# Place columns from a bf16 view and three slots of outgoing sums, in a two-layer relational GNN on one core

## The chip, the cores and the metric

The kernel runs on one core of a Trainium2 chip. The metric is the device time of one execution in microseconds; the kernel before takes 2361.72 us (median of 3 runs, 2359.91 to 2362.99). The engines are PE (matrix products), DVE (vector), ACT (scalar), POOL (here the issuer of indirect DMAs) and SP (here the issuer of plain DMAs). Each works through its own list of instructions in order and meets the others at semaphores.

## The reference, cut to what matters

```
h = relu(layernorm(x))                          # 50000 x 128
for l in range(2):
    m    = relu(h[src] + edge_attr)             # 50000 edges, dst sorted
    sums = segment_sum(m, type * n + dst)       # one row per (type, dst)
    mean = sums / max(count, 1)
    h    = sum over r of mean[r] @ w[l][r] + h @ root[l] + bias[l]
    h    = batchnorm(h);  after layer 0 also relu
out = x + h
```

## The kernel before, in words

The 50000 edges are cut into 394 tiles of 127 edges (and one that overlaps). A group `g` is four tiles, one from each of four streams: tile `t` belongs to stream `t // NG`, with `NG` = 99 groups. Each layer `l` is a loop over the 99 groups (the first and the second loop below), followed by a stage over all nodes.

In a loop a group passes these steps, each engine running its own iteration `i`:

- POOL gathers the rows `h[src]` of one tile by an indirect DMA (L838), some groups ahead of their use: 20 in the first loop, 9 in the second, falling to 8.
- DVE takes the statistics of the gathered rows (first loop, L1150), adds the edge rows (L1181), and builds for each edge a one-hot column scaled by 1/count, the type matrix `pm` (L1198, `columns`).
- PE turns the messages and sorts them by type with `pm` (`turn`, L1706, in two halves `h`), ACT copies them out (L1480), PE multiplies by the eight weights (`products`, L1739, in two halves `b`), ACT copies the products out (L1489, L1498).
- First loop only: PE computes with `place_column` (L1725) in which row of its tile each (type, dst) pair belongs: 8 products of a 128x128 piece of `pm` with one column of `ikey_t`, all f32, of which the profile records two passes each, so 16 per group. DVE rounds the result (`places_in`, L1212, L1214) and, in both loops, builds the matrix `sm` of equal places (`same_node`, L1224).
- PE sums over equal nodes (`node_sums`, L1775); ACT carries the first row on (L1511) and copies the sums into one of `OB` = 4 slots of `ob` (`sums_out`, L1520), after the DMAs that read the slot four groups ago have landed.
- The sums go to memory in two ways. Tiles in two spans (stream 0, groups 1 to 95; stream 1, groups 1 to 24) are written by SP as a window of 112 rows (`window_rows`, L720 to L725), at an address that SP loads from `first_i`. The others are scattered by POOL (L853): two tiles per group in groups 1 to 24, three from group 25. The scatter of a group's stream 2 waits for `tr_ps`, that is for the second half of `turn(g + 5)`.

In iteration `i` DVE does `group_stats(i+4)`, `edge_sum(i+3)`, `columns(i+3)`, `same_node(i-1)`, `places_in(i+1)`; PE does `products(i,0)`, `place_column(i+1)`, `turn(i+2,0)`, `products(i,1)`, `turn(i+2,1)`, `node_sums(i-1)`; ACT does `carry(i-1)`, `sums_out(i-2)`, and the copies.

SP's list for group `n` of the first loop is: edge rows of `n` (L701, after `edge_sum(n-4)`), the windows of group `n - LAG` with `LAG` = 10 (after their `sums_out` and after the windows of the group before have landed), then, for groups that have one (odd groups from 9, all groups from 22 to 95), the load of half a chunk of node rows of `x` for `group_stats(n)` (L740), and the store of an earlier half (L715). The waits for the windows thus stand ahead of the load of the half chunk.

Of the kernel before, what the change touches and what calls it, by code (L numbers as in the profile page):

```python
# [41 lines left out]
def gnn_kernel(nc, x, src, dst, edge_attr, edge_type, weight, root, bias, gamma, beta, out):  # L42
# [27 lines left out]
    NB = NTP // P  # L70
    NG = -(-NT // H)
# [4 lines left out]
    HB, XB, SM, OB = 20, 4, 2, 4  # L76
# [8 lines left out]
    MT, LAG = 3, 10  # L85
# [36 lines left out]
    WROWS = 112  # L122
    SPANS = ((1, NG - 4), (NG + 1, NG + 24))
    WIDE = [t for a, b in SPANS for t in range(a, b + 1)]
    WB = WIDE[-1] // P + 1
    assert all(a % NG > 0 and b % NG + 2 < NG and a // NG == b // NG for a, b in SPANS) and WROWS < P
# [5 lines left out]
    def in_window(g):  # L132

        return [t for t in tiles(g) if t in WIDE]

    def windows(gg):

        return sum(len(in_window(k % NG)) for k in range(gg + 1))
# [9 lines left out]
    with ctx:  # L148
# [54 lines left out]
        near_end = sb("near_end", [1, len(SPANS)])  # L203
        to_spare = sb("to_spare", [1, 1])
        first_i = sb("first_i", [1, WB * P], I32)

# [71 lines left out]
        src_t = early([P, NTP], U32)  # L278
        idx_t = early([P, NTP], U32)
        dst_t = early([P, NTP])  # L280
        ikey_t = early([P, NTP])
        inv_t = early([P, NTP])
# [10 lines left out]
        ob = early([P, OB, H, D])  # L293
        place_at = early([P, NG + 1, NH, H])
        place_i = early([P, NH, H], I32)
        early([P, 2 * P * H - (NG + 2) * NH * H - (RC - P) + W4 - NG * H])

        pm = mk_mem[:, 0:2 * H * RC].rearrange("p (s j c) -> p s j c", s=2, j=H)
        sm = mk_mem[:, 4 * H * RC:6 * H * RC].rearrange("p (s b j e) -> p s b j e", s=2, b=NH, j=H)
# [10 lines left out]
        tm_inv = ob[:, OB - 1, :, :]  # L310
# [357 lines left out]
        def _(sp):  # L668
# [49 lines left out]
            def window_rows(g, l):  # L718
                gg = l * NG + g
                for t in in_window(g):  # L720
                    sp.wait_ge(ob_ready, gg + 1)
                    if gg > 0:
                        wait(sp, wide_out, 16 * windows(gg - 1))
                    first = sp.value_load(first_i[0:1, t:t + 1], min_val=0, max_val=P * (F + WB * P - 1))
                    sp.dma_start(acc[l][bass.ds(first, WROWS), :], ob[1:1 + WROWS, gg % OB, t // NG, :]).then_inc(wide_out, 16)  # L725

# [211 lines left out]
        def _(dve):  # L938
# [24 lines left out]
            v.tensor_copy(src_t[:, :], ps_t[0][:, :]).then_inc(src_ready, 1)  # L963
# [8 lines left out]
            for k, (a, b) in enumerate(SPANS):  # L972
                if k > 0:
                    own.link(v.tensor_scalar(behind[:, :], t0, float(SPARE_ROW + P * a), None, ALU.is_ge))
                    own.link(v.tensor_tensor(is_wide[:, :], is_wide[:, :], behind[:, :], ALU.add))
                own.link(v.tensor_scalar(behind[:, :], t0, float(SPARE_ROW + P * b), None, ALU.is_gt))
                own.link(v.tensor_tensor(is_wide[:, :], is_wide[:, :], behind[:, :], ALU.subtract))
            own.link(v.scalar_tensor_tensor(over[:, :], over[:, :], -float(WROWS), is_wide[:, :], ALU.add, ALU.mult))
# [9 lines left out]
            for a, b in SPANS:  # L988
# [54 lines left out]
            for k, (a, b) in enumerate(SPANS):  # L1043
                end = (b // NG + 1) * NG
                own.link(v.tensor_tensor(near_end[:, k:k + 1], dst_t[0:1, end:end + 1], dst_t[0:1, b:b + 1], ALU.subtract))
                own.link(v.tensor_scalar(near_end[:, k:k + 1], near_end[:, k:k + 1], float(WROWS), None, ALU.is_lt))
# [6 lines left out]
            own.mark(v.tensor_scalar(spares, iota_f[0:1, 0:WB * P], float(P), float(SPARE_ROW), ALU.mult, ALU.add))  # L1053
# [5 lines left out]
            own.link(v.tensor_copy(idx_t[:, :], ps_y[0][:, :]))  # L1059
# [65 lines left out]
            def in_order(sorted_):  # L1125
# [5 lines left out]
                def counts_in():  # L1131
                    dve.wait_ge(inv_ps, 5)
                    own.link(v.tensor_copy(inv_t[:, :], ps_side[:, :]))
# [68 lines left out]
                def places_scaled():  # L1202

                    own.link(v.tensor_scalar(dst_t[:, 0:NT], inv_t[:, 0:NT], 1e-6, None, ALU.max))
                    own.link(v.reciprocal(dst_t[:, 0:NT], dst_t[:, 0:NT]))
                    v.tensor_tensor(ikey_t[:, 0:NT], ikey_t[:, 0:NT], dst_t[:, 0:NT], ALU.mult).then_inc(scaled_ready, 1)

                def places_in(g):
                    w = len(tiles(g))
                    dve.wait_ge(place_ps, g + 1)  # L1210
                    at = ps_side[:, 0:NH * H].rearrange("p (b j) -> p b j", b=NH)
                    own.link(v.tensor_scalar(place_i[:, :, 0:w], at[:, :, 0:w], 0.25, None, ALU.add))  # L1212
# [731 lines left out]
```

## Time and profile before

| what | value |
|---|---|
| median of 3 runs | 2361.72 us |
| the profiled execution, its own time | 2347.37 us |
| its span (first to last instruction) | 2345.3 us |
| PE, DVE, ACT, POOL busy | 1950.2, 1434.1, 1193.5, 1443.9 us |
| POOL's indirect DMAs | 394 gathers and 275 scatters in each loop |

The profile gives the busy time of each engine, the time that an engine sat idle ahead of an instruction and who released it, and the granted clock of PE as a fraction of 2.4 GHz. Times are in us from the first instruction. The first loop runs from about 101 us to 959 us; the second ends at about 2086 us. POOL shows 0.30 us of "issue" between two indirect DMAs that follow one another without a wait.

### The profile page before, as it was taken

How to read it: one execution, taken by the hardware profiler on the slowest of the kernel's cores; microseconds unless marked ns; L12 is line 12 of the kernel's file. 1: busy time of each engine (PE TensorE's matmuls, PEld its weight loads, DVE VectorE, ACT ScalarE, POOL GpSimd, SP SyncE). 2: the span in 40 equal slices, each digit the busy share in tenths (PEclk: the TensorE clock that was granted, in tenths of full speed). 3: DMA queues.
4: the chain of work that ended last, by engine and by line, in shares of the span. 5: the costliest groups of instructions: out<-in, count | busy, mean ns of one | idle time of the engine just before them, and what ended most of it. 6: DMA issues, size and time to landing. Idle time of an engine off the chain costs nothing. (4 is left out here: it accounts for less than half of the span.)

```text
span 2345.3 us, 58410 instructions
## 1 busy us (share of the span) xinstructions
PE 1950.2 (83%) x22268; PEld 1623.0 (69%) x22268; DVE 1434.1 (61%) x4328; ACT 1193.5 (51%) x2472; POOL 1443.9 (62%) x1377
## 2 busy tenths in 40 slices
PE   2499999999998889799788887787778787769866
PEld 1288888888777767799676675666556566659855
DVE  8766777777776565488765554444444444528554
ACT  0166777877776665344244443343333343424565
POOL 6746777777777775200377777777777777741000
PEclk8599999999999999899898999988998889979966
DMA  8724555555554553799633333333323333259799
GB/s 325 304 83 130 148 158 162 157 153 157 148 152 137 155 159 92 283 418 417 222 111 110 110 107 96 97 93 98 89 83 97 88 99 90 68 198 329 243 416 402
DMA packets 260695, 409.54 MB, mean 175 GB/s; under 512 B 38627, under 2 KB 170334, under 8 KB 260412
## 3 DMA queue, kind: packets, MB, share of 16 engines
q1 hardware_dynamic: 192566, 225.92, 29.2%
q0 software_dynamic: 46192, 99.84, 14.7%
q10 hardware_dynamic: 21654, 79.99, 8.4%
q8 instruction: 181, 2.97, 0.5%
q14 instruction: 102, 0.84, 0.1%
HBM read 255.41 MB, written 150.19 MB: 173 GB/s over the span
## 5 line engine op out<-in xcount | busy, mean ns | idle before, releaser
L853 POOL DMA_INDIRECT acc<-arena x550 | 583.9, 1062 | 223.6 <-issue 160.6
L1775 PE MATMUL ps_o<-arena 128*128 128x128 f32 x3152 | 458.9, 306 | 217.8 <-DVE arena L1224 215.2
L1775 PEld LDWEIGHTS ps_o<-arena 128*128 128x128 f32 x3152 | 420.8, 215 | 305.6 <-DVE arena L1224 298.5
L838 POOL DMA_INDIRECT arena<-h_rows,arena x394 | 438.9, 1114 | 301.0 <-DMA h_rows<-chunk_mem 181.2
L838 POOL DMA_INDIRECT arena<-in_x_dram,arena x394 | 403.4, 1024 | 125.5 <-issue 119.7
L1706 PE MATMUL ps_t<-arena 128*128 128x256 f32 x1576 | 453.2, 411 | 12.1 <-DVE arena L1198 8.1
L1198 DVE TENSOR_SCALAR arena<-arena 128x256 f32<-128x256 f32 x788 | 273.9, 410 | 128.3 <-PE ps_o L1725 128.1
L1184 DVE TENSOR_TENSOR arena<-arena,bn_b 128x512 f32<-128x512 f32 (+1 forms) x99 | 69.7, 704 | 448.7 <-DMA arena<-h_rows,arena 448.7
L1706 PEld LDWEIGHTS ps_t<-arena 128*128 128x128 f32 x1576 | 274.7, 194 | 96.2 <-issue 69.5
L1511 ACT ACTIVATE arena<-ps_o 1x512 f32<-1x512 f32 (+1 forms) x196 | 113.2, 577 | 423.7 <-PE ps_o L1775 423.6
L1480 ACT ACTIVATE arena<-ps_t 128x512 f32<-128x512 f32 x396 | 233.2, 589 | 179.7 <-PE ps_t L1706 179.5
L1224 DVE TENSOR_TENSOR arena<-arena 128x512 f32<-128x512 f32 (+1 forms) x396 | 254.2, 683 | 8.9 <-PE ps_o L1775 8.8
L1739 PE MATMUL ps_y<-arena 128*32 128x128 f32 x6304 | 228.1, 289 | 0.0
L1739 PE MATMUL ps_s<-arena 128*32 128x128 f32 x6304 | 219.2, 281 | 0.0
L1739 PEld LDWEIGHTS ps_y<-arena 128*32 128x32 f32 x6304 | 171.1, 115 | 49.1 <-issue 39.0
L1725 PEld LDWEIGHTS ps_o<-arena 128*128 128x128 f32 x1576 | 185.0, 193 | 21.4 <-issue 20.6
L1725 PE MATMUL ps_o<-arena 128*128 128x1 f32 x1576 | 193.4, 253 | 1.1 <-DVEq L1213 1.1
L1739 PEld LDWEIGHTS ps_s<-arena 128*32 128x32 f32 x6304 | 165.0, 112 | 39.6 <-issue 27.9
L1460 ACT ACTIVATE arena<-arena,nmr,rstd 128x128 f32<-128x128 f32 x394 | 162.3, 484 | 41.3 <-DVE nmr L1170 37.1
L1520 ACT ACTIVATE arena<-ps_o 128x512 f32<-128x512 f32 (+1 forms) x198 | 113.1, 571 | 59.0 <-issue 54.8
L1150 DVE BATCH_NORM_STATS2 st<-arena 128x6 f32<-128x128 f32 x394 | 86.0, 281 | 64.3 <-DMA arena<-in_x_dram,arena 61.7
L1569 ACT ACTIVATE ht<-ps_t 128x512 f32<-128x512 f32 x98 | 52.9, 592 | 85.6 <-PE ps_t L1834 85.6
(281 smaller groups left out, 2399.8 us busy)
## 6 DMA issues: line engine op xcount, KB each, us to landing
arena<-in_edge_attr_dram SPq DMA_DIRECT2D x190, 256.0 KB
chunk_mem<-acc SPq DMA_DIRECT2D x55, 512.0 KB, 8.4
acc<-arena ACTq DMA_DIRECT2D x28, 896.0 KB, 24.0
arena<-in_x_dram SPq DMA_DIRECT2D x45, 512.0 KB, 9.7
arena<-acc SPq DMA_DIRECT2D x43, 512.0 KB, 12.4
chunk_mem<-hn_rows SPq DMA_DIRECT2D x41, 512.0 KB, 12.7
out_dram<-arena ACTq DMA_DIRECT2D x38, 512.0 KB, 9.0
acc<-arena SPq DMA_DIRECT2D x238, 56.0 KB
```

Of the source, the lines that this page charges most:

```text
L838: pool.indirect_dma_start(out=hb[:, hb_slot(gg), t // NG, :], out_offset=None, in_=(x, h1_tab)[l], in_offset=at(src_t[:, t:t + 1])).then_i ...
L853: pool.indirect_dma_start(out=acc[l], out_offset=at(idx_t[:, t:t + 1]), in_=ob[:, gg % OB, t // NG, :], in_offset=None, **how).then_inc(co ...
L1198: ins = v.tensor_scalar(pm[:, gg % 2, j, :], iota_f[:, :], slot_t[:, t:t + 1], inv_t[:, t:t + 1], ALU.is_equal, ALU.mult)
L1224: ins = v.tensor_tensor(sm[:, gg % SM, b, 0:w, :], iota_f[:, 0:P].unsqueeze(1).to_broadcast([P, w, P]), place_at[:, g, b, 0:w].unsqueeze(2 ...
L1460: ins = a_.activation(row, row, ACT.Relu, scale=rstd[:, g % 2, j:j + 1], bias=nmr[:, g % 2, j:j + 1])
L1480: a_.activation(mt_at(gg)[:, a:b, :].rearrange("p j c -> p (j c)"), ps_t[h][:, 0:(b - a) * RC], ACT.Relu).then_inc(m_ready, 1)
L1511: a_.activation(to, ps_sum[0:1, 0:w * D], ACT.Copy).then_inc(carried, 1)
L1520: a_.activation(ob[:, gg % OB, 0:w, :].rearrange("p w d -> p (w d)"), ps_sum[:, 0:w * D], ACT.Copy).then_inc(ob_ready, 1)
L1706: last = te.matmul(ps_t[h][:, (j - a) * RC:(j - a + 1) * RC], hb[:, hb_slot(gg), j, :], pm[:, gg % 2, j, :], start=True, stop=True)
L1725: last = te.matmul(ps_side[:, k:k + 1], pm[:, g % 2, j, b * P:(b + 1) * P], ikey_t[:, t:t + 1], start=True, stop=True)
L1739: last = te.matmul(product_bank(gg, b)[q * CAP:(q + 1) * CAP, j * D:(j + 1) * D], mt_at(gg)[:, j, r * CAP:(r + 1) * CAP], w_sb[l][:, r * D ...
L1775: last = te.matmul(ps_sum[:, c], sm[:, gg % SM, b, j, :], yb[:, gg % 2, b, j, :], start=b == 0, stop=b == NH - 1)
```

## The change

The place is computed from the upper 16 bits of each f32 of `pm` (a bf16 view with a stride of two), and the scaled place `ikey_t` is split into two bf16 parts that lie beside one another (`place_b`, in the memory of `dst_t`), so that each of the 8 products takes one bf16 weight and two bf16 columns. DVE adds the two columns up again (`place_mid`). The outgoing sums get `OB` = 3 slots instead of 4, each with room for two further tiles, which the spans as set here never use (`further(g)` is empty in every group, since `WROWS` is 112 for each tile). `LAG` goes from 10 to 7. `products(i,1)` waits for `ob_ready`, that is for `sums_out(i-2)`, in place of `second_half(i-2)`. The first window of each span also waits until the scatters of the group before it have landed. Several tables are cut from 512 to 400 columns and moved.

```
-    HB, XB, SM, OB = 20, 4, 2, 4
+    HB, XB, SM, OB = 20, 4, 2, 3
...
-    MT, LAG = 3, 10
+    MT, LAG = 3, 7
...
-        place_at = early([P, NG + 1, NH, H])
+        place_at = early([P, (NG + 1) * NH * (H + FURTHER) // 2]).bitcast(BF16).rearrange("p (g b j) -> p g b j", g=NG + 1, b=NH)
+        place_b = dst_t[:, 0:NT].bitcast(BF16).rearrange("p (t k) -> p t k", k=2)
...
                     sp.wait_ge(ob_ready, gg + 1)
                     if gg > 0:
                         wait(sp, wide_out, 16 * windows(gg - 1))
+                    if t - 1 not in WIDE:
+                        sp.wait_ge(scat_out[(gg - 1) % OB], 16 * tiles_done(gg - 1, OB))
...
-                    own.link(v.tensor_scalar(dst_t[:, 0:NT], inv_t[:, 0:NT], 1e-6, None, ALU.max))
+                    own.link(v.tensor_scalar(dst_t[:, 0:NT], inv_t[:, 0:NT].bitcast(BF16)[:, 1:2 * NT:2], 1e-6, None, ALU.max))
                     own.link(v.reciprocal(dst_t[:, 0:NT], dst_t[:, 0:NT]))
-                    v.tensor_tensor(ikey_t[:, 0:NT], ikey_t[:, 0:NT], dst_t[:, 0:NT], ALU.mult).then_inc(scaled_ready, 1)
+                    own.link(v.tensor_tensor(ikey_t[:, 0:NT], ikey_t[:, 0:NT], dst_t[:, 0:NT], ALU.mult))
+                    own.link(v.tensor_copy(place_b[:, :, 0], ikey_t[:, 0:NT]))
+                    v.tensor_tensor(place_b[:, :, 1], ikey_t[:, 0:NT], place_b[:, :, 0], ALU.subtract).then_inc(scaled_ready, 1)
...
-                    own.link(v.tensor_scalar(place_i[:, :, 0:w], at[:, :, 0:w], 0.25, None, ALU.add))
+                    own.link(v.tensor_copy(place_mid[:, :, 0:w], at[:, :, 0:w, 1]))
+                    own.link(v.scalar_tensor_tensor(place_i[:, :, 0:w], at[:, :, 0:w, 0], 0.25, place_mid[:, :, 0:w], ALU.add, ALU.add))
...
-                    last = te.matmul(ps_side[:, k:k + 1], pm[:, g % 2, j, b * P:(b + 1) * P], ikey_t[:, t:t + 1], start=True, stop=True)
+                    top = pm[:, g % 2, j, b * P:(b + 1) * P].bitcast(BF16)[:, 1:2 * P:2]
+                    last = te.matmul(ps_side[:, 2 * k:2 * k + 2], top, place_b[:, t, :], start=True, stop=True)
...
-                    wait(pe, (yb_ready, yb1_ready)[b], gg - 1)
+                    wait(pe, (yb_ready, ob_ready)[b], gg - 1)
```

In the setup DVE gets a handful of further one-column instructions (`width`), one after the other.

On PE the instructions of one iteration of the first loop stand like this before (`ps_o1` is the bank of the places, `ps_t0` and `ps_t1` those of the two halves of `turn`, `ps_s0` and `ps_s1` those of the products):

```order
L1739 MATMUL ps_s0<-arena 32x128 [waits yb_ready,m_ready]
L1739 MATMUL ps_s0<-arena 32x128 x15
L1725 MATMUL ps_o1<-arena 128x1 [waits cnt_got,cidx_ready]
L1725 MATMUL ps_o1<-arena 128x1 x7
L1706 MATMUL ps_t0<-arena 128x256 [waits m_ready,keyb_read,t_ready]
L1706 MATMUL ps_t0<-arena 128x256
L1739 MATMUL ps_s1<-arena 32x128 [waits yb1_ready]
L1739 MATMUL ps_s1<-arena 32x128 x15
L1706 MATMUL ps_t1<-arena 128x256 [waits m_ready]
L1706 MATMUL ps_t1<-arena 128x256
```

and now, at the same place:

```order
L1777 MATMUL ps_s0<-arena 32x128 [waits yb_ready,m_ready]
L1777 MATMUL ps_s0<-arena 32x128 x15
L1763 MATMUL ps_o1<-arena 128x2 [waits cnt_got,cidx_ready]
L1763 MATMUL ps_o1<-arena 128x2 x7
L1743 MATMUL ps_t0<-arena 128x256 [waits m_ready,keyb_read,t_ready]
L1743 MATMUL ps_t0<-arena 128x256
L1777 MATMUL ps_s1<-arena 32x128 [waits ob_ready]
L1777 MATMUL ps_s1<-arena 32x128 x15
L1743 MATMUL ps_t1<-arena 128x256 [waits m_ready]
L1743 MATMUL ps_t1<-arena 128x256
```

The order is the same; the place columns have two columns instead of one, and the second half of the products waits for `ob_ready`.

On SP, at the start of the first loop before, behind the edge rows of group 4 (L701 edge rows, L740 half chunk, L724 and L725 one window each, here those of group 1):

```order
L701 DMA arena<-in_edge_attr_dram 128x4x128 [waits t_ready] x5
L740 DMA spare<-in_x_dram 128x512
L701 DMA arena<-in_edge_attr_dram 128x4x128 [waits t_ready] x2
L724 TENSOR_LOAD first_i [waits ob_ready]
L724 ISA x2
L725 ISA
L725 DMA acc<-arena 112x128
```

and now (L714 edge rows, L739 and L741 one window each, L759 half chunk):

```order
L714 DMA arena<-in_edge_attr_dram 128x4x128 [waits t_ready] x4
L739 TENSOR_LOAD arena [waits scat_out0,ob_ready]
...
L714 DMA arena<-in_edge_attr_dram 128x4x128 [waits t_ready]
L739 TENSOR_LOAD arena [waits wide_out,ob_ready]
L739 ISA x2
L741 ISA
L741 DMA acc<-arena 112x128
L739 TENSOR_LOAD arena [waits wide_out,ob_ready]
...
L759 DMA spare<-in_x_dram 128x512
```

The first load of a half chunk (group 9) stood ahead of every window; now it stands behind the four windows of groups 1 and 2, the first of which also wait for the scatters of group 0.

## Rows read from the trace of the kernel before

**Rows 1.** Stretches A:B, length, busy us (instructions) of PE PEld DVE ACT POOL, PEclk, DMA.

```profile
136.74:331.66 194.92, 194.75 (x2546) 162.31 (x2546) 143.65 (x618) 139.78 (x329) 132.17 (x129) 1.00 0.47 134
331.66:880.00 548.34, 512.63 (x6614) 427.86 (x6613) 394.92 (x1783) 400.13 (x956) 423.00 (x412) 0.98 0.53 154
880.00:959.00 79.00, 69.74 (x886) 59.60 (x885) 33.02 (x122) 41.12 (x91) 47.93 (x49) 0.98 0.36 117
1200.00:2000.00 800.00, 640.89 (x7683) 505.41 (x7681) 387.03 (x761) 328.18 (x591) 626.60 (x570) 0.90 0.34 97
```

**Rows 2.** POOL's waits at 136 to 332 and 880 to 960: us, times, longest.

```profile
POOL acc L853 <- PE ps_t L1706: 27.5, 14, 8.6
...
POOL acc L853 <- PE ps_t L1706: 18.0, 5, 4.9
```

**Rows 3.** Timeline, one iteration: start, us, engine, line, count [idle before, releaser].

```profile
501.06 0.69 DVE L1181 TENSOR_TENSOR arena<-arena 128x512 f32<-128x512 f32 x1
501.24 1.95 PE L1725 MATMUL ps_o<-arena 128*128 128x1 f32 x16
501.55 0.57 ACT L1520 ACTIVATE arena<-ps_o 128x512 f32<-128x512 f32 x1
503.05 1.11 PE L1706 MATMUL ps_t<-arena 128*128 128x256 f32 x4
503.23 1.38 DVE L1198 TENSOR_SCALAR arena<-arena 128x256 f32<-128x256 f32 x4 [1.47 <-PE ps_o L1725]
504.84 1.29 DVE L1224 TENSOR_TENSOR arena<-arena 128x512 f32<-128x512 f32 x2
506.04 0.16 DVE L1212 TENSOR_SCALAR arena<-ps_o 128x8 int32<-128x8 f32 x1
506.18 2.05 PE L1775 MATMUL ps_o<-arena 128*128 128x128 f32 x16
506.35 0.17 DVE L1214 CAST arena<-arena 128x8 f32<-128x8 int32 x1
507.34 0.85 DVE L1155 BATCH_NORM_STATS2 st<-spare 128x6 f32<-128x128 f32 x4
509.17 1.95 PE L1725 MATMUL ps_o<-arena 128*128 128x1 f32 x16
```

**Rows 4.** Weight loads of a bf16 line (L1653) and of L1725: ns min/median/max.

```profile
L1653 PEld LDWEIGHTS ps_s<-arena x8: 95/105/151, 15.7 to 32.1; 128*128 128x128 bf16 x8
...
L1725 PEld LDWEIGHTS ps_o<-arena x1576: 186/192/334, 113.3 to 939.8; 128*128 128x128 f32 x197
```

**Rows 5.** POOL's timeline: the stream-2 scatters of groups 0, 3 and 23.

```profile
148.97 0.98 POOL L853 DMA_INDIRECT acc<-arena  x1 [8.64 <-PE ps_t L1706]
...
172.83 0.99 POOL L853 DMA_INDIRECT acc<-arena  x1 [0.30 <-issue]
...
331.66 1.00 POOL L853 DMA_INDIRECT acc<-arena  x1 [1.39 <-PE ps_t L1706]
```

**Rows 6.** Timeline: `sums_out(2)`, two windows on SP's queue, first use of a half chunk.

```profile
151.25 0.57 ACT L1520 ACTIVATE arena<-ps_o 128x512 f32<-128x512 f32 x1
152.49 1.48 SPq L725 DMA_DIRECT2D acc<-arena  x2
157.68 0.85 DVE L1155 BATCH_NORM_STATS2 st<-spare 128x6 f32<-128x128 f32 x4
```

**Rows 7.** The loads of half chunks (L740, 82 of them).

```profile
DMA to landing us min/median/max: 2.7/3.5/5.5
```

**Rows 8.** Timeline: last scatter of a group, and the `sums_out` that waits for its slot.

```profile
556.20 0.99 POOL L853 DMA_INDIRECT acc<-arena  x1 [0.30 <-issue]
...
559.87 0.60 ACT L1520 ACTIVATE arena<-ps_o 128x512 f32<-128x512 f32 x1 [2.65 <-issue]
```

**Rows 9.** POOL's timeline: last gather of the first loop, last wait for `turn`.

```profile
912.31 0.97 POOL L838 DMA_INDIRECT arena<-in_x_dram,arena  x1 [0.30 <-issue]
...
936.40 0.97 POOL L853 DMA_INDIRECT acc<-arena  x1 [2.93 <-PE ps_t L1706]
```

More of the change, by code:

```diff
@@ L70, in gnn_kernel @@
     NB = NTP // P
+    NTA = -(-NT // 8) * 8
     NG = -(-NT // H)
@@ L120, in tiles, with further @@
         return [s * NG + g for s in range(H) if s * NG + g < NT]
-    WROWS = 112
-    SPANS = ((1, NG - 4), (NG + 1, NG + 24))
-    WIDE = [t for a, b in SPANS for t in range(a, b + 1)]
+    SPANS = ((1, NG - 4, 112, 1), (NG + 1, NG + 24, 112, 1))
+    WIDE = [t for a, b, rows, n in SPANS for t in range(a, b + 1)]
+    WROWS = {t: rows for a, b, rows, n in SPANS for t in range(a, b + 1)}
     WB = WIDE[-1] // P + 1
-    assert all(a % NG > 0 and b % NG + 2 < NG and a // NG == b // NG for a, b in SPANS) and WROWS < P
+    FURTHER = 2
+    assert all(a % NG > 0 and b % NG + 2 < NG and a // NG == b // NG and rows < n * P for a, b, rows, n in SPANS)
+    def further(g):
+        return [t // NG for t in tiles(g) if t in WROWS and WROWS[t] >= P]
     def listed(g):
@@ L136, in windows @@
     def windows(gg):
-        return sum(len(in_window(k % NG)) for k in range(gg + 1))
+        return sum(len(in_window(k % NG)) + len(further(k % NG)) for k in range(gg + 1))
+    assert all(len(further(g)) <= FURTHER and (not further(g) or len(tiles(g)) == H) for g in range(NG))
+    assert all(further(g) == list(range(further(g)[0], further(g)[-1] + 1)) for g in range(NG) if further(g))
     ORDER = [(g, t) for g in range(NG) for t in tiles(g)]
@@ L987, in _ @@
             own.link(v.memset(behind[:, :], 1.0))
-            for a, b in SPANS:
+            for a, b, rows, n in SPANS:
                 own.link(v.scalar_tensor_tensor(behind[:, :], t0, float(SPARE_ROW + P * (b + 1)), behind[:, :],
@@ L1042, in _ @@
             dve.wait_ge(flag_ps, 1)
-            for k, (a, b) in enumerate(SPANS):
+            for k, (a, b, rows, n) in enumerate(SPANS):
                 end = (b // NG + 1) * NG
                 own.link(v.tensor_tensor(near_end[:, k:k + 1], dst_t[0:1, end:end + 1], dst_t[0:1, b:b + 1], ALU.subtract))
-                own.link(v.tensor_scalar(near_end[:, k:k + 1], near_end[:, k:k + 1], float(WROWS), None, ALU.is_lt))
+                own.link(v.tensor_scalar(near_end[:, k:k + 1], near_end[:, k:k + 1], float(rows), None, ALU.is_lt))
             own.link(v.tensor_copy(most[0:1, :], ps_s[0][0:1, 0:1]))
@@ L1052, in _ @@
             spares = srcf[0:1, :, :].rearrange("p b e -> p (b e)")[:, 0:WB * P]
-            own.mark(v.tensor_scalar(spares, iota_f[0:1, 0:WB * P], float(P), float(SPARE_ROW), ALU.mult, ALU.add))
+            for b in range(WB):
+                own.mark(v.tensor_scalar(spares[:, b * P:(b + 1) * P], iota_f[0:1, 0:P], float(P), float(SPARE_ROW + b * P * P), ALU.mult, ALU.add))
             own.join()
@@ L1419, in _ @@
                 slow.link(v.scalar_tensor_tensor(firsts, dst_t[:, :], -BIG, firsts, ALU.add, ALU.mult))
-                slow.link(v.tensor_scalar(idx_t[:, :], firsts, BIG, None, ALU.add))
+                slow.link(v.tensor_scalar(idx_t[:, :], firsts[:, 0:NTA], BIG, None, ALU.add))
                 slow.link(v.tensor_scalar(ikey_t[:, :], ikey_t[:, :], -1.0, float(P), ALU.mult, ALU.add))
@@ L1751, in products_any @@
                     wait(pe, yb_ready, gg - 1)
-                    wait(pe, yb1_ready, gg - 1)
+                    wait(pe, ob_ready, gg - 1)
                     for j, t in enumerate(tiles(g)):
@@ L1776, in node_sums @@
                                              start=b == 0, stop=b == NH - 1)
+                    if sorted_:
+                        for k, j in enumerate(further(g)):
+                            for b in range(NH):
+                                last = te.matmul(product_bank(gg, 1)[:, k * D:(k + 1) * D], sm[:, gg % SM, b, H + k, :], yb[:, gg % 2, b, j, :],
+                                                 start=b == 0, stop=b == NH - 1)
                     last.then_inc(o_ps, 1)
```

58 lines of the change are left out of this document (40 added, 18 removed).

## Prediction

> **What bounds the kernel now.** I read the busy times by stretch first, since the two loops have different limits, then POOL's waits, then one iteration in the timeline. POOL puts 0.30 us between two indirect DMAs. In the second loop it is busy 626.60 us with 570 instructions, and 570 x 0.30 = 171.0 us lie between them: 797.6 of 800 us [rows 1]. In the middle of the first loop it is 423.00 + 412 x 0.30 = 546.6 of 548.3 us. In both, POOL alone sets the pace, and what PE saves there is worth nothing. POOL has idle time in two stretches only. In the front of the first loop, groups 0 to 23, it has 194.92 - 132.17 - 129 x 0.30 = 24.1 us, and PE is busy for 194.75 of 194.92 us: here PE sets the pace. The wait list says the same: 14 waits for the second half of `turn`, 27.5 us with their gaps [rows 2]. At the end of the loop five such waits come to 18.0 us, 16.5 without the gaps. All that the change can give is in these 24 + 16 us, because the loop ends with POOL's last scatter and the node stage starts behind it. The part of the 24 that cannot go is most of the first wait, 8.64 us [rows 5]: `turn(5)` is two iterations behind the first sums.
>
> The iteration of the front takes 509.17 - 501.24 = 7.93 us on PE [rows 3].
>
> **The change part by part.**
>
> *Place columns on PE.* The 16 passes of L1725 start at 501.24 and the next product, L1706, at 503.05: 1.81 us, 0.113 us a pass. Now there are 8 passes. No row shows a bf16 product of two columns with a stride in its weights. Upper bound: a pass as long as an f32 one, 8 x 0.113 = 0.90 us. Lower bound: nothing but issue, near 0.2 us. The nearest row is the bf16 weight load of L1653, 95 ns at its shortest against 192 ns for L1725 [rows 4], so half a pass: 0.45 us, which I take. PE's iteration becomes 7.93 - 1.81 + 0.45 = 6.57 us (7.02 with the upper bound).
>
> *DVE.* It now waits 1.47 us per iteration for the place column (L1198). Without the wait its iteration is 6.46 us. The added `place_mid` copy is one more 8-element instruction with its wait; L1212 to L1214 is 0.31 us from start to start, so 6.77 us. So PE and DVE would allow about 6.8 us, below POOL's own pace in this stretch, (132.17 + 38.7) / 24 = 7.12 us a group.
>
> *LAG 7: what SP's queue now holds back.* Moved ahead by three groups are the windows, and behind them on SP stand the edge rows of the next group and, at once, the half chunk for `group_stats(n)` (L740). Before, the window of `n - 10` had long been ready. Now SP stands at the window of `n - 7`, whose `sums_out` runs in ACT's iteration `n - 5`, while DVE wants the half chunk at the start of its iteration `n - 4`. That makes a loop over two iterations: L1155 to the end of L1181 507.34 to 509.68 (L1181's start 501.06 plus 7.93 plus its 0.69), 2.34 us; L1198 to the end of L1224, 2.90; to L1775, 0.05; from L1775 to the end of the next `sums_out`, 506.18 to 510.05, 3.87 [rows 3]; from the end of a `sums_out` to SP's first window, 151.82 to 152.49, 0.67; two windows, 1.48 [rows 6]; the load to landing, 3.5 us at the median [rows 7]. Sum 14.8, so 7.4 us per iteration in the front, which is longer than POOL's 7.12. From group 25 there is one window (some 1.1 us less), 6.9 us per iteration, and POOL needs more than 8 there: covered.
>
> *The start.* The windows of group 1 now wait for the scatters of group 0, and the half chunk of group 9 stands behind them and behind those of group 2. The stream-2 scatter of group 0 was at 148.97; two iterations that are 1.2 us shorter give 146.6. The stream-3 scatter ends 3.6 us later (two pieces of 1.28 and one of 0.98), and lands 559.87 - 557.19 = 2.7 us after that [rows 8]: 152.9. Then 0.67 + 1.48 for the windows of group 1, about 2.7 for their landing (the shortest of rows 7; no row shows a window's own), 0.67 + 1.48 for those of group 2: 159.5 or so with a little overlap; with 3.5 us the half chunk is there at 163. DVE wanted it at 157.68 before [rows 6] and would want it at about 154. So DVE stands still for some 9 us, once. From 163 the steps are 2.34 + 2.90 + 0.05 to `node_sums(4)`, then 2.99 to the place column, 0.65 for it and its gap, 3.1 for the rest up to the second half of `turn(8)`: 175, when POOL can scatter stream 2 of group 3. Before it did so at 172.83 [rows 5]. The loss here, 2.2 us, holds the setup as well: five more one-column instructions at no more than 0.31 us each and two over 394 columns at no more than the 0.69 us of L1181, against shorter copies and three cheaper place columns before the first sums; I take these as even, within 1.5 us either way.
>
> *From group 3 to 23.* Before: 331.66 - 172.83 = 158.8 us for 20 groups, 7.94 each. Now 20 x 7.42 = 148.4. Gain 10.4, less 2.2: **8.2 us** by group 23. Its bounds: with a landing of 2.7 us the iteration is 7.0 and POOL's 7.12 holds, 14 us; if the first load were hidden too, 16.4; with 5.5 us, 8.4 per iteration, a loss of 12 us.
>
> *The end.* Each of the five waits hangs on a chain with a place column in it. The first two are shorter by 1.36 us each. The last three are in consecutive iterations behind the last gather (912.31, wait over at 936.40 [rows 9]), so the savings add up: 4.1 us. Sum **6.8 us**. Bounds: 0 if the three slots or the clock take it, 12 if the first two waits go wholly and the iterations shorten by DVE's wait too.
>
> *Three slots, and `ob_ready` ahead of the second half of the products.* `turn(g+5)`, second half, now stands behind `sums_out(g+1)`, which waits for the scatters of group `g - 2`; before it was `g - 4`. From the end of that group's last scatter: 2.7 us landing, 0.6 for L1520, some 2.2 for half the products and half the turn: 5.5 us. POOL reaches the stream-2 scatter of `g` one group and about two pieces later, 7.12 + 2.6 = 9.7 us in the front and over 11 afterwards. So POOL finds it done, by 4 us: 0.
>
> *The rest* (tables of 400 columns, `place_at` in bf16) lies beside POOL's work: 0.
>
> Sum 8.2 + 6.8 = **15.0 us**. Against the profile's own 2347.37 us that is 2332.4. The median of the runs lies 14.35 us above the profile, and I leave that as it is: 2361.72 - 15.0 = **2346.7 us**.
>
> **A rule of the Trainium skill against it.** PE's granted clock is 1.00 in the front at full load and 0.90 in the second loop, where PE is busy for 640.89 of 800 us [rows 1]; a PE with less to do gets the 1.2 GHz level more often. In the front PE would be busy for about 6.6 of 7.4 us, 89%; in the middle stretch it was 93% and the clock 0.98. I take the clock as kept; at 0.90 PE's iteration would be 7.3 us and still not the longest. The Trainium skill (TensorE: Matmul & The Clock Gate, Part 1, "What's actually happening") says that the slow level is the default and that activity lifts it, so that a relieved PE can lose part of what it was given. By that rule the end would suffer, where PE stands still between gathers: at half rate for half of it, 6.8 us shrink to 3.4 and the sum to 11.6, which is still inside the forecast's own span. The trace agrees in direction, by the 0.90.
>
> Another row speaks to POOL. Its instruction takes 132.17 / 129 = 1.02 us with DVE busy for 74% of the time, and 626.60 / 570 = 1.10 us with DVE at 48%. The Trainium skill (SBUF — State Buffer, "SBUF: two separate sides") holds that some vector instructions lock POOL out while it writes descriptors; a denser DVE would then stretch POOL's pieces. These rows show no growth with DVE's share, so I add nothing; if the 0.04 us over the shortest 0.98 grew with DVE's share by a fifth, it were 1 us.
>
> **Rivals.** (1) *The half chunk is not late*: landings near the shortest, or ACT earlier than in rows 3, since its copy waits for a PE that is done sooner. Then the front goes at POOL's pace and gives 14 to 17 us, the sum is 21 to 25, 2337 to 2341. For it: two small loads that share SP's queue with little else. Against: the order on SP leaves no way around the wait. (2) *SP's queue becomes the bound*: the same loop with a landing of 4.5 us or more gives 7.9 us and over, the front gains nothing and loses the start, the sum is 0 to +5 us, 2357 to 2362; from a landing of 5.8 us it is slower than before beyond doubt. For it: 5.5 us occurs. Against: the median of 82 loads is 3.5. (3) *Slower: POOL starved by three slots.* Place: the stream-2 scatter of every group in both loops. It decides once the chain of 5.5 us exceeds the 9.7 to 11 us that POOL is away, for example when a half-speed PE or a late scatter adds 5 us. Price: each 0.3 us per group over 198 groups is 59 us, so even a quarter of that makes the kernel slower: 2365 and up. Against it: POOL waits nowhere in 1200 to 2000 us, where PE runs at 0.90. (4) *Nothing*: the front's gain is used up by the start, and the end gives 3: 2355 to 2361.
>
> **How the numbers follow.** The forecast (2341 to 2352): 0.50. Rival 1: 0.20. Rival 2: 0.10. Rival 3: 0.10. Rival 4: 0.10. No change is within 0.2%, 4.7 us, the least that a measurement of this kernel tells apart: 2357 to 2366.4. Faster: 0.50 + 0.20 + 0.05 of rival 4 = 0.75. Same: most of rival 2, half of rival 4: 0.14. Slower: rival 3 and a rest of rival 2: 0.11. The range, 2331 to 2361, leaves out rival 3 and a little on either side, some 0.2.
>
> **What would show it.** In the profile after: L1763 in 8 passes of about 0.45 us per group; L1180, the first on a half chunk, waits at about 154 us for some 9 us on a DMA from SP, and again for a shorter time in odd groups up to 23; POOL's stream-2 scatter of group 3 near 175 us and of group 23 near 323; PE's iteration 7.4 us there; no waits of POOL in the second loop. Wrong would be a front at 7.1 us without DVE's wait (rival 1), or waits of POOL for `turn` in the middle of a loop (rival 3).

## The result and the profile after

The changed kernel takes 2351.0 us (median of 20 runs) against 2360.7 us for the kernel before in the same series: ratio 0.9961, 95% interval 0.995 to 0.9971, or 7 to 12 us less. In a second series, on another chip, it was 2336.2 against 2340.9 us, ratio 0.9975 (0.9961 to 0.9989). The forecast was 15.0 us less, 2346.7 us, with a range of 2331 to 2361. It came inside the range, with 9.7 us in the first series and 4.6 in the second.

The profiled executions are no measure of 10 us: that of the kernel before was 2347.37 us in a series with a median of 2360.7, and 2348.51 in another with 2343.9. So totals are compared by ratios of runs, and the profile is read for places. I took times in it from POOL's scatters, which come in the same order in every kernel here.

**By stage.** Start of the scatter named, in us; "join" is POOL's last scatter of the first loop (L881, now L900); the second loop runs from scatter 280 to scatter 550, counted from 0. Two profiles each, the second from a later run.

| | first scatter | group 3, stream 2 | group 23, stream 2 | join | second loop | span |
|---|---|---|---|---|---|---|
| before | 136.7 / 136.9 | 172.8 / 173.0 | 331.7 / 332.2 | 961.5 / 961.5 | 874.6 / 871.3 | 2345.3 / 2346.4 |
| after | 133.2 / 132.7 | 170.0 / 170.5 | 321.6 / 321.8 | 949.0 / 949.5 | 882.6 / 874.3 | 2344.9 / 2331.4 |

By the end of the first loop 12 us are won, in both profiles: 10 by group 23 and the rest behind it. The second loop wins nothing, and in one profile it lost 8.

The windows of the profile after, which answer to [rows 1] (length, busy us of PE, PEld, DVE, ACT, POOL, then PEclk, DMA share, GB/s):

```profile
133.21:321.55 188.34, 161.76 (x2342) 128.59 (x2340) 147.87 (x638) 138.57 (x325) 132.37 (x129) 0.95 0.45 131
321.55:869.00 547.45, 445.42 (x6105) 359.04 (x6105) 411.95 (x1832) 399.82 (x956) 423.09 (x409) 0.90 0.50 153
869.00:949.00 80.00, 63.96 (x834) 53.02 (x830) 38.30 (x148) 42.57 (x95) 51.05 (x52) 0.89 0.45 142
```

PE was busy for all of the front; now it is for 161.76 of 188.34 us. Its granted clock fell from 1.00 (2.4 GHz throughout) to 0.95 there and from 0.98 to 0.90 in the middle, both a mean over the two levels of 2.4 and 1.2 GHz; in the middle POOL waits nowhere for PE longer than its usual 0.3 us, after the 0.75 us ahead of group 23's own scatter. POOL's busy time is what it was, so what the front lost are POOL's waits. They answer to [rows 2]: POOL's waits at 136 to 332 and 880 to 960 us (total, times, longest):

```profile
POOL acc L872 <- PE ps_t L1743: 19.1, 8, 6.3
...
POOL acc L872 <- PE ps_t L1743: 12.6, 5, 3.0
```

One iteration in the front, to be read beside [rows 3] (start, us, engine, line):

```profile
138.42 0.35 PE L1763 MATMUL ps_o<-arena 128*128 128x2 bf16 x8
...
138.63 1.11 PE L1743 MATMUL ps_t<-arena 128*128 128x256 f32 x4
...
138.81 1.38 DVE L1223 TENSOR_SCALAR arena<-arena 128x256 f32<-128x256 f32 x4 [0.72 <-PE ps_o L1763]
...
144.73 0.35 PE L1763 MATMUL ps_o<-arena 128*128 128x2 bf16 x8
```

From the first place column to the next product are 0.21 us where it was 1.81; the iteration takes 144.73 - 138.42 = 6.31 us. It is one without a half chunk; before, those take 7.90 us (7.93 with one). DVE waits 0.72 us for the column where it waited 1.47.

The start of the windows, SP's queue and DVE's first half chunk:

```profile
147.95 1.54 SPq L741 DMA_DIRECT2D acc<-arena  x2
...
149.53 0.43 SPq L714 DMA_DIRECT2D arena<-in_edge_attr_dram  x1
...
151.54 1.46 SPq L741 DMA_DIRECT2D acc<-arena  x2
...
153.05 0.77 SPq L759 DMA_DIRECT2D spare<-in_x_dram  x1
...
156.41 0.87 DVE L1180 BATCH_NORM_STATS2 st<-spare 128x6 f32<-128x128 f32 x4 [6.71 <-DMA spare<-in_x_dram]
...
161.63 3.78 PE L1813 MATMUL ps_o<-arena 128*128 128x128 f32 x16 [6.99 <-DVE arena L1258]
```

The load of the half chunk stands behind the windows of groups 1 and 2, as the prediction said. DVE waits 6.71 us for it, and PE 6.99 us for DVE. POOL's scatters of stream 2 of groups 0, 3 and 23, as in [rows 5]:

```profile
142.09 0.98 POOL L872 DMA_INDIRECT acc<-arena  x1 [5.18 <-PE ps_t L1743]
...
170.04 0.99 POOL L872 DMA_INDIRECT acc<-arena  x1 [6.31 <-PE ps_t L1743]
...
321.55 1.47 POOL L872 DMA_INDIRECT acc<-arena  x1 [0.75 <-PE ps_t L1743]
```

The wait of 8.64 us at group 0 is 5.18 now, and the half chunk comes back as 6.31 us at group 3. Two groups of the page tell of the three slots: ACT's `sums_out` and PE's products now wait.

```profile
L1777 PE MATMUL ps_y<-arena 128*32 128x128 f32 x6304 | 229.2, 289 | 110.4 <-ACT arena L1557 110.2
...
L1557 ACT ACTIVATE arena<-ps_o 128x512 f32<-128x512 f32 (+1 forms) x198 | 116.3, 588 | 301.2 <-DMA acc<-arena 209.0
```

Before, ACT's idle time ahead of `sums_out` was 59.0 us:

```profile
L1520 ACT ACTIVATE arena<-ps_o 128x512 f32<-128x512 f32 (+1 forms) x198 | 113.1, 571 | 59.0 <-issue 54.8
```

None of the 301 us makes POOL wait in the second loop: there every gap of POOL's from 1200 to 2000 us is its usual 0.3.

### The profile page after: what moved, and what is told of

It is laid out like the page before. It is cut to its first block and busy times, and to the rows that moved or that the text cites. A ratio compares the mean times of both kernels' runs of the same rounds, so it can differ in the third digit from the quotient of the medians.

```text
span 2344.9 us, 56943 instructions
## 1 busy us (share of the span) xinstructions
PE 1828.8 (78%) x21480; PEld 1491.0 (64%) x21480; DVE 1463.0 (62%) x4434; ACT 1194.5 (51%) x2472; POOL 1456.8 (62%) x1377
## 5 line engine op out<-in xcount | busy, mean ns | idle before, releaser
L872 POOL DMA_INDIRECT acc<-arena x550 | 593.6, 1079 | 207.6 <-issue 157.0
L1813 PEld LDWEIGHTS ps_o<-arena 128*128 128x128 f32 x3152 | 414.6, 208 | 164.8 <-DVE arena L1258 136.2
L1813 PE MATMUL ps_o<-arena 128*128 128x128 f32 x3152 | 430.6, 294 | 98.4 <-DVE arena L1258 94.1
L1743 PE MATMUL ps_t<-arena 128*128 128x256 f32 x1576 | 492.9, 440 | 13.5 <-DVE arena L1223 7.7
L857 POOL DMA_INDIRECT arena<-in_x_dram,arena x394 | 409.1, 1038 | 125.4 <-issue 117.9
L1743 PEld LDWEIGHTS ps_t<-arena 128*128 128x128 f32 x1576 | 296.3, 209 | 109.9 <-issue 69.3
L1777 PE MATMUL ps_y<-arena 128*32 128x128 f32 x6304 | 229.2, 289 | 110.4 <-ACT arena L1557 110.2
L1777 PE MATMUL ps_s<-arena 128*32 128x128 f32 x6304 | 235.0, 294 | 49.6 <-ACT arena L1557 49.5
L1777 PEld LDWEIGHTS ps_y<-arena 128*32 128x32 f32 x6304 | 170.7, 115 | 161.6 <-ACT arena L1557 141.8
L1777 PEld LDWEIGHTS ps_s<-arena 128*32 128x32 f32 x6304 | 174.4, 117 | 93.6 <-ACT arena L1557 61.3
L1951 PE MATMUL ps_t<-ident,arena 128*128 128x128 f32 x304 | 65.2, 379 | 32.8 <-ACT arena L1659 27.8
L1532 ACT ACTIVATE arena<-ps_s 128x512 f32<-128x512 f32 (+1 forms) x99 | 58.1, 587 | 57.7 <-PE ps_s L1777 56.9
```

The costliest lines, as they stand in the source:

```text
L857: pool.indirect_dma_start(out=hb[:, hb_slot(gg), t // NG, :], out_offset=None, in_=(x, h1_tab)[l], in_offset=at(src_t[:, t:t + 1])).then_i ...
L872: pool.indirect_dma_start(out=acc[l], out_offset=at(idx_t[:, t:t + 1]), in_=ob[:, gg % OB, t // NG, :], in_offset=None, **how).then_inc(co ...
L1743: last = te.matmul(ps_t[h][:, (j - a) * RC:(j - a + 1) * RC], hb[:, hb_slot(gg), j, :], pm[:, gg % 2, j, :], start=True, stop=True)
L1777: last = te.matmul(product_bank(gg, b)[q * CAP:(q + 1) * CAP, j * D:(j + 1) * D], mt_at(gg)[:, j, r * CAP:(r + 1) * CAP], w_sb[l][:, r * D ...
L1813: last = te.matmul(ps_sum[:, c], sm[:, gg % SM, b, j, :], yb[:, gg % 2, b, j, :], start=b == 0, stop=b == NH - 1)
L1951: last = te.transpose(ps_t[q][:, j * D:(j + 1) * D], sums[:, a:a + D], ident[:, :])
```

## The experiments

All ran beside the kernel before; the ratios are to it. The theory is the prediction's: the front is held by half chunks that stand behind windows, the slots cost nothing, and in the second loop POOL sets the pace by itself. The rival is that slots and lag cost time of their own.

**e0, the changed kernel again.**

> The changed kernel once more, for a second profile and for a time beside the next three on one chip. If the places of gain are those of the first profile: POOL's scatter of stream 2 of group 3 near 170.0 us and of group 23 near 321.6, DVE's first wait for a half chunk (L1180) 6 to 7 us, the last scatter of the first loop some 12 us earlier than before. The second loop is open: in the first profile of the changed kernel POOL needed 8.1 us more than before from scatter 280 to scatter 550. If that belongs to the change, it shows here again (over 880 us); if it is spread between runs, anything from 870 to 885. Time 2351 within 3 us.

Measured: 2336.2 us, 0.9975 (0.9961 to 0.9989). 170.5, 321.8, a first wait of 6.77 us at L1180, join at 949.5: the first loop repeats within 0.5 us. The second loop took 874.3 us, so the 8 us of the first profile are spread between executions, not a fixed cost. The expected 2351 us were those of another chip; there the kernel before took 2360.7 us and here 2340.9, so only the ratios can be compared.

**e1, the place columns alone.** From the changed kernel (and the last edit in the products of the second path too); `FURTHER` only sizes buffers here. The smaller tables and the additions to the setup stay in.

```
-    HB, XB, SM, OB = 20, 4, 2, 3
+    HB, XB, SM, OB = 20, 4, 2, 4
...
-    MT, LAG = 3, 7
+    MT, LAG = 3, 10
...
-    FURTHER = 2
+    FURTHER = 0
...
-                    wait(pe, (yb_ready, ob_ready)[b], gg - 1)
+                    wait(pe, (yb_ready, yb1_ready)[b], gg - 1)
```

> The changed kernel with four slots and windows ten groups behind as before, and the second half of the products waiting as before: the bf16 place columns alone. Theory A, the front is held by half chunks that stand behind windows in SP's queue: no wait at L1180, PE's iteration 6.3 us, the stream-2 scatter of group 23 at 306 to 312 us in place of 321.6 (POOL's own pace of 7.12 us a group from 142.1), 2337 to 2342 us. Theory B, the front after the change goes at POOL's pace anyway: group 23 at 320 to 323, 2351 us. Theory C, the three slots are where part of the gain comes from: the stream-2 scatters wait for the turn again, 2354 or more.

Measured: 2324.3 us, 0.9923 (0.9908 to 0.9938), 16.6 us less than before and 12 less than e0 on the same chip. Theory A, with group 23 at 312.9, just over its 306 to 312. POOL's waits of e1 at 136 to 332 us, and its stream-2 scatter of group 23:

```profile
POOL acc L872 <- PE ps_t L1743: 5.2, 1, 5.2
```

```profile
312.85 1.00 POOL L872 DMA_INDIRECT acc<-arena  x1 [0.30 <-issue]
```

One wait is left, that of group 0, and there is none at L1180. All of the gain is in what e1 keeps, the place columns above all (no run takes the smaller tables apart from them); the slots, the lag and the later wait together take 12 of 16.6 us back. But of the 8.9 us ahead of e0 at group 23 only 5.4 are left at the join (944.1): from scatter 49 to 230 e1 needs 530.2 us where e0 needs 522.1, with no wait of POOL's. This made me look at the length of POOL's instructions (e6).

**e2, the load ahead of the windows.** From the changed kernel:

```
                     if l > 0 or n >= XB:
                         edge_rows(n, l)
-                    if n >= LAG:
-                        window_rows(n - LAG, l)
 
                     k = early_half(n)
...
+                    if n >= LAG:
+                        window_rows(n - LAG, l)
                     k = early_half(n - 5)
```

> The changed kernel with three slots, but SP issues the load of a half chunk ahead of the windows of its iteration, so that it stands behind windows eight groups back and not seven. Theory A: the loop of 14.8 us then goes over three iterations, 4.9 us each, and is no bound; the first wait at L1180 shrinks from 6.7 to about 3.5 us, the later ones are gone, the stream-2 scatter of group 23 comes at 308 to 314 us, 2339 to 2344 us. Theory B: as the changed kernel, 321.6 us and 2351. Theory C, the windows are now what is late (a load ahead of them delays the scatter that waits for them): POOL waits for windows, 2355 or more.

Measured: 2339.1 us, 0.9986 (0.9976 to 0.9997). The mechanism came as A said: the first wait at L1180 is 4.0 us, there is no other, group 23 is at 317.0 (317 and not 308 to 314). The time did not: the join is at 951.3, later than e0's 949.5. POOL waits for nothing longer than 0.3 us; from scatter 49 to 230 it needs 533.0 us, since its instructions are longer. A gain in the front was given back by the middle.

**e3 and e9, the slots alone, twice.** From the kernel before:

```
-    HB, XB, SM, OB = 20, 4, 2, 4
+    HB, XB, SM, OB = 20, 4, 2, 3
...
-    MT, LAG = 3, 10
+    MT, LAG = 3, 7
```

> The kernel before with three slots and windows seven groups behind, the place columns in f32 as before, and the second half of the products not behind the outgoing sums. Theory A, the slots bring nothing by themselves and cost the half chunk's wait: L1155 waits once for 3 to 6 us at about 154 us, PE's iteration stays at 7.9 us, the stream-2 scatter of group 23 comes at 332 to 337 us, 2361 to 2366 us. Theory B, the fewer slots give part of the gain: faster than before by 3 us or more.

> The kernel before with three slots and lag seven alone, once more. Its first runs were 11 us slower than before (1.0039), but its profile agreed with that of the kernel before within 2 us in every stage. Theory A, the cost is real and lies in the length of POOL's instructions, which the one profile did not show: ratio 1.002 to 1.005 again, and a second loop of 873 us or more. Theory B, it was a chance of that series: 0.999 to 1.002.

Measured: 1.0039 (1.0025 to 1.0052) and 1.0038 (1.0024 to 1.0052), some 9 us slower by either ratio, on two chips. The cost is real. In e3 the half chunk's wait is not one of 3 to 6 us but 14 short ones at 100 to 340 us, 10.0 us in all, which do not move POOL's scatters. The profiles don't hold the cost: group 23 at 332.8 and 332.5, join at 962.0 and 964.2, second loop 871.1 and 872.4, all within 3 us of before.

**b0, the kernel before again**, for its profile.

> The kernel before once more, for its profile: the three slots alone (e3) cost 11 us in the runs, and their profile has nothing beside it from the same time. Theory A, the cost lies in the second loop, where POOL sets the pace and its instructions become longer: from scatter 280 to scatter 550 the kernel before takes 860 to 865 us against 871.1 with three slots, and the front and the end of the first loop agree within 2 us. Theory B, the cost lies in the first loop: the scatter 275 comes 5 us or more earlier than the 961.96 of three slots.

Neither theory: 871.3 us in the second loop and the join at 961.5. Since the profiled execution of b0 was above its series' median and that of e3 below (2348.2 of 2352.1), single profiles can't place this cost. Where e3 loses stays open.

**e4, four slots with lag 7**, from e1:

```
-    MT, LAG = 3, 10
+    MT, LAG = 3, 7
```

> Four slots with the windows seven groups behind, and the second half of the products waiting as before; against the four slots with ten (2324.3 us, ratio 0.9923) only the lag differs. Theory A, the lag is what costs: the half chunks wait in SP's queue, L1180 waits for 20 us or so in the front, the stream-2 scatter of group 23 comes at 318 to 322 us, ratio 0.996 to 0.999. Theory B, the number of slots costs: no such waits or no loss by them, ratio 0.991 to 0.994.

Measured: 0.994 (0.992 to 0.996), between the two. DVE's waits at 100 to 340 us show the lag at work, with four slots:

```profile
DVE st L1180 <- DMA spare<-in_x_dram: 14.8, 9, 6.8
...
DVE st L1180 <- DMA arena<-in_x_dram: 8.3, 6, 4.0
```

Group 23 comes at 322.4, as with three slots: the front's 9 us belong to the lag. By the interval of its ratio the rest can't be split between lag and slots.

**e5, the earlier wait**, from the changed kernel (and the same in the products of the second path):

```
-                    wait(pe, (yb_ready, ob_ready)[b], gg - 1)
+                    wait(pe, (yb_ready, yb1_ready)[b], gg - 1)
```

> The changed kernel, three slots and windows seven groups behind, but the second half of the products waits for the second half of the copy as before and not for the outgoing sums. Theory A, as predicted the later wait is hidden: ratio 0.996 to 0.999, as the changed kernel (0.9975 beside the other runs). Theory B, the later wait carries the cost of 12 us between three and four slots: ratio 0.991 to 0.994 and no idle time of PE at L1777.

Measured: 0.996 (0.9944 to 0.9977). Theory A: PE has no idle time ahead of L1777 any more, and the time is that of the changed kernel. The later wait is hidden, as predicted, as far as an interval of some 4 us either way can tell.

**e6, the compare by scalar.** From e1, with `place_at` in f32:

```
                     for b in range(NH):
-                        ins = v.tensor_tensor(sm[:, gg % SM, b, 0:w, :], iota_f[:, 0:P].unsqueeze(1).to_broadcast([P, w, P]),
-                                              place_at[:, g, b, 0:w].unsqueeze(2).to_broadcast([P, w, P]), ALU.is_equal)
+                        for j in range(w):
+                            ins = v.tensor_scalar(sm[:, gg % SM, b, j, :], iota_f[:, 0:P], place_at[:, g, b, j:j + 1], ones[:, 0:1],
+                                                  ALU.is_equal, ALU.mult)
```

> Four slots with lag ten, and same_node (L1258) no longer as two compares of two tensors of 512 columns each but as eight compares of 128 columns with a column of the places as scalar; the places kept in f32 for that. In six profiles POOL's instructions in the second loop take 1.30 to 1.35 us where they overlap a same_node and 1.00 to 1.02 where not, 58 to 64 us in all over 0.975 us each. Theory A, the compare of two tensors holds POOL up: the eight compares don't, the second loop from scatter 280 to 550 takes 810 to 835 us in place of 866.6, the whole 2265 to 2295 us, ratio 0.968 to 0.980. Theory B, the overlap is a coincidence of phase: 860 to 872 us there, ratio 0.991 to 0.995.

Measured: 2259.2 us, 0.9636 (0.9612 to 0.966), some 85 us less than before, from an edit that adds 1180 instructions to DVE. Theory A, and more than it asked in the time. The second loop took 819.9 us. What the earlier profiles show is this, in the second loop of the kernel before:

```profile
1500.45 1.38 DVE L1198 TENSOR_SCALAR arena<-arena 128x256 f32<-128x256 f32 x4
...
1500.97 1.04 POOL L838 DMA_INDIRECT arena<-h_rows,arena  x1 [0.30 <-issue]
...
1501.74 1.28 DVE L1224 TENSOR_TENSOR arena<-arena 128x512 f32<-128x512 f32 x2
...
1502.32 1.52 POOL L838 DMA_INDIRECT arena<-h_rows,arena  x1 [0.31 <-issue]
...
1504.15 0.99 POOL L853 DMA_INDIRECT acc<-arena  x1 [0.30 <-issue]
```

The indirect DMA that starts inside `same_node` takes 1.52 us, its neighbours 1.04 and 0.99. Sorted by what of DVE each of POOL's 623 instructions between scatters 280 and 550 overlaps, number and mean us:

| second loop | `same_node` | adds of two tensors | neither |
|---|---|---|---|
| before | 168, 1.344 | 185, 1.064 | 270, 0.972 |
| after | 164, 1.352 | 188, 1.094 | 271, 0.975 |
| e1 | 178, 1.302 | 187, 1.041 | 258, 0.972 |
| e6 | 257, 1.002 | 185, 1.065 | 181, 0.970 |
| e10 | 184, 1.030 | 186, 1.041 | 253, 0.973 |

An overlap alone costs little; what counts is which instruction of DVE runs when the DMA starts, and for how long it still runs. Above, the DMA of 1502.32 starts inside the compares, which end at 1503.02, and it ends 0.82 us behind them. In this loop of the kernel before, of the indirect DMAs that start inside an add of two tensors (0.05 us or more behind its start, 0.15 or more ahead of its end), all 105 end 0.82 to 0.87 us behind the add. Of 71 that start inside the two compares, 66 end 0.81 to 0.86 us behind the second. And of 75 that start inside an instruction of `columns`, which reads one tensor and two scalars, 65 end 0.83 to 0.87 us behind it; the other ten are held through the compares that follow.

So e6 shows that the two compares were what cost the time (the places in f32 were not, for the kernel before has them too). It does not show that their two tensors are the reason, for the new compares are also shorter: 0.34 us each, where two of 0.68 us stood one behind the other. In e6 the 75 indirect DMAs that start inside a compare take 0.97 us on average, like this one:

```profile
1444.97 2.15 DVE L1259 TENSOR_SCALAR arena<-arena,ones 128x128 f32<-128x128 f32 x8
...
1445.56 0.94 POOL L857 DMA_INDIRECT arena<-h_rows,arena  x1 [0.30 <-issue]
```

Eight short compares of two tensors would tell length from tensors; no run has them.

The same sort says what was given back in the first loop: from scatter 49 to 230 the instructions that overlap `edge_sum` are 7.5 us longer than 0.975 us each in e0, but 16.5 in e1 and 19.0 in e2. About as many overlap it (77, 80 and 80), but more of them start inside it: 26 in e0, 41 in e1 and 45 in e2. POOL has shifted against DVE; that the faster front is what shifts it fits, but was not tested by itself.

**e10, the compare in one step**, from e6:

```
-                            ins = v.tensor_scalar(sm[:, gg % SM, b, j, :], iota_f[:, 0:P], place_at[:, g, b, j:j + 1], ones[:, 0:1],
-                                                  ALU.is_equal, ALU.mult)
+                            ins = v.tensor_scalar(sm[:, gg % SM, b, j, :], iota_f[:, 0:P], place_at[:, g, b, j:j + 1], None,
+                                                  ALU.is_equal)
```

> Four slots, lag ten and the compare by scalar, but in one step (is_equal) without the product with one. Theory A: one tensor in memory is all that it reads, as in two steps, so POOL is held up as little, and DVE's instruction is shorter than the 0.34 us of two steps: second loop 816 to 824 us, ratio 0.960 to 0.964. Theory B, by the Trainium skill (SBUF — State Buffer, Who interferes with whom), which says that a scalar compare can run in a mode that takes the port shared with POOL: the instruction takes clearly less than 0.34 us, and POOL's instructions that overlap it are longer than 1.02 us again: second loop 830 us or more, ratio over 0.967.

Measured: 2254.8 us, 0.9641 (0.9623 to 0.9659), second loop 818.6 us: theory A in the second loop, in time no different from e6. Two signs of theory B came as well, but small: a compare takes 0.30 us and a DMA beside one 1.03. In e10, DVE's compares and POOL beside them:

```profile
1436.26 1.05 POOL L857 DMA_INDIRECT arena<-h_rows,arena  x1 [0.30 <-issue]
...
1437.03 1.67 DVE L1259 TENSOR_SCALAR arena<-arena 128x128 f32<-128x128 f32 x8
...
1437.61 0.98 POOL L857 DMA_INDIRECT arena<-h_rows,arena  x1 [0.30 <-issue]
```

**e7, the changed kernel with e6's compare**, and **e8, the kernel before with it.**

> The changed kernel, three slots and lag seven, with same_node as eight compares by scalar and its places in f32. The four slots with that compare took 2259.2 us, ratio 0.9636. Theory A, what three slots and lag seven cost is the half chunks' wait in the front, and the second loop goes at POOL's pace whatever the slots: second loop from scatter 280 to 550 at 818 to 824 us, L1180 waits in the front, ratio 0.966 to 0.970. Theory B, the three slots cost in the second loop too: 826 us or more there, ratio over 0.970.

> The kernel before, f32 place columns and four slots, with same_node as eight compares by scalar. Theory A, the compare alone gives the second loop (820 us in place of 871) and some 10 us of the middle, and the place columns' gain of 16.6 us then comes on top of it for the kernel with both: ratio 0.970 to 0.976. Theory B, with POOL less held up PE sets the pace in more places, and the f32 place columns cost more than 16.6 us: ratio 0.976 to 0.985.

Measured: e7 0.9712 (0.9691 to 0.9733), second loop 817.7 us as A said, but with a ratio over A's 0.970. Group 23 comes at 323.4 where e6 has 313.5, and the join 8 us later than there: again the lag costs in the front. The kernel is 0.8%, some 18 us, behind e6; what is not in those 8 us is not placed. e8 0.9955 (0.9936 to 0.9973), slower still than B allowed: its second loop is as short (816.9 us), but its join is at 1004.6, 43 us later than before. DVE's columns (line group; busy, mean ns, idle before), in the kernel before and in e8:

```profile
L1198 DVE TENSOR_SCALAR arena<-arena 128x256 f32<-128x256 f32 x788 | 273.9, 410 | 128.3 <-PE ps_o L1725 128.1
```

```profile
L1198 DVE TENSOR_SCALAR arena<-arena 128x256 f32<-128x256 f32 x788 | 277.6, 414 | 152.2 <-PE ps_o L1726 150.8 <-PE ps_t L1707 1.4
```

In the first loop the compare lengthens DVE's part of the iteration (2.14 us for eight beside 1.29 for two), and DVE still waits for the f32 place columns, 150.8 us where it was 128.1. DVE and PE take turns: PE's iteration is 8.83 us where it was 7.93, and POOL waits 116.0 us for `turn` in that loop where it waited 45.8. With the bf16 columns of e6 the join is at 932.9. The two edits are worth 16.6 and 9 us alone and 85 together.

The best version is e6 or e10, four slots, lag ten, bf16 place columns and the compare by scalar, at a ratio of 0.964; it beats both kernels.

## Why the prediction was right, and where it was not

- *Where the time could be won* held: only the front and the end of the first loop became shorter, by POOL's waits for `turn` (27.5 to 19.1 and 18.0 to 12.6 us).
- *Place columns*: 0.45 us was taken, 0.21 measured, the lower bound. The iteration is 6.31 us and not 6.57 where it has no half chunk; with one, in e1's first such groups, it is 6.57 to 6.80, near the 6.8 that the prediction took for DVE. The cheaper columns also moved the first sums by 3.5 us, which the prediction had set at nothing.
- *Half chunk behind the windows*: the place and the instruction were right; the wait was 6.7 us and not 9: the windows of group 2 followed those of group 1 after 3.6 us, where 1.48 + 2.7 + 0.67 = 4.9 were supposed. The load landed 3.4 us after its issue, and everything came 4 to 7 us sooner. The shorter waits of later groups came too (with the first, 17 waits and 23.2 us by 340 us). Group 3 came at 170.0 and not 175, group 23 at 321.6 and not 323. From group 3 to 23 it took 151.5 us, 148.4 forecast. That group 23 came so near is luck in part: a start 5 us better and a pace 3 us worse than forecast.
- *The end*: 6.8 us forecast. POOL's waits fell by 5.4; from group 23 to the join 2.3 are left (629.8 to 627.5), for in between, from scatter 49 to 230, POOL needed 525.0 us and not 522.4. Of the two terms of the sum this is the one that was mis-sized.
- *The sum*: the first profile has 12.5 us by the join where 15.0 were forecast, 10.1 by group 23 (8.2 forecast) and 2.3 behind it (6.8). The runs have 9.7 and 4.6; what is missing from 12.5 no profile places.
- *The clock as kept* was wrong: 0.95, 0.90 and 0.89 where it had been 1.00, 0.98 and 0.98. At the end, where the prediction set a slower clock against 3.4 of 6.8 us, POOL's waits still fell by 5.4. What the clock cost no run separates.
- *The later wait for `ob_ready`*: hidden, shown by e5.
- *Three slots at no cost*: this step failed. The slots, the lag and the later wait cost 12 us by e1 against e0, and slots and lag some 9 by e3 and e9. The prediction priced the lag's half chunk, as part of the front, and found no wait of POOL's for the slots; there is none. In the front 9 us are shown to be the lag's (e1, e4), of which 5.4 are left at the join. The rest is not placed.
- *POOL's instructions as they were*: this failed, and it hid the largest gain. The prediction read two means, 1.02 and 1.10 us, against DVE's busy share, found no growth and added nothing. The mean hid the pairs: it is not DVE's share that counts but which DVE instruction an indirect DMA starts in, and how long that still runs. The Trainium skill (SBUF — State Buffer, "Who interferes with whom") says that a vector instruction with two inputs in SBUF contends with a GpSimd instruction that reads SBUF; the traces agree for the compares and the adds, with 1.34 us against 0.97 and 105 of 105 held to the add's end. That two inputs are what it takes they do not show, since `columns`, with one tensor, holds POOL too. The same section of the Trainium skill names scalar instructions in a mode that takes both ports; whether `columns` runs in it no run shows, and in e10 the compare in one step shows 1.03 us, so little of that.
- *Rival 1* (the half chunk not late, 21 to 25 us) is what e1 is, with 16.6: the front went at POOL's pace, but from scatter 49 to 230 POOL needed 530.2 us where the kernel before needs 522.4.

## What to carry to other kernels

Where an engine is the bound, look at the length of its single instructions and sort them by what runs when they start, before the waits; a mean over a stretch hides a collision of some 0.6 us per group that is 60 us in a loop. A gain ahead of a stage that another engine paces can be given back there without any wait, when the two engines' instructions meet at other moments. Reducing slots and lags in a queue that also carries loads puts the loads behind whatever the lag waits for.

## What was not expected of the hardware

- POOL's indirect DMAs take 0.97 us with nothing of DVE's two-tensor work beside them, and 1.30 to 1.35 beside a `tensor_tensor` compare of 2 x 512 columns; beside compares of 128 columns with a scalar they take 1.00 to 1.03.
- An indirect DMA that starts while DVE is inside an add of two tensors, or inside a scalar compare of 256 columns (`columns`), ends some 0.84 us behind that instruction (105 of 105 and 65 of 75 in the second loop of the kernel before). Inside e6's scalar compares of 128 columns it is not held in 72 of 75 cases.
- Eight bf16 passes of two columns, with every second 16-bit word of an f32 tile as weights, take 0.21 us on PE up to the next product, where 16 f32 passes of one column took 1.81.
- The granted clock of PE fell from 0.98 to 0.90 in the middle of the first loop, where PE was busy 445 of 547 us and no longer 513 of 548; POOL waited for PE nowhere there longer than 0.3 us.
